# The loads of u move from SyncE's queue to ScalarE's, four steps ahead

**Profiler page.** The page is one execution under the profiler, slowest core; times in us unless marked ns, Lnnn a source line. Parts: engine busy times, 40 slices in busy tenths (PEclk is TensorE's granted clock), DMA queues, the critical chain, the costliest instruction groups (busy, mean ns, idle before and its releaser), DMA issues. The chain is left out here.

```text
span 9518.7 us, 146253 instructions
## 1 busy us (share of the span) xinstructions
PE 6790.7 (71%) x43074; PEld 2754.0 (29%) x43074; DVE 7227.4 (76%) x7063; ACT 5479.8 (58%) x11302; POOL 6176.8 (65%) x4103
## 2 busy tenths in 40 slices
PE   5677767677767776776666777776776577777888
PEld 1222222222222222222222222222222345543333
DVE  6888888888888888888888888888887455555555
ACT  4566666666666666666666666666665344443333
POOL 4788877778877777777778787878886322220000
PEclk7777777777777777777777777778776555567988
DMA  5777777777777777777777777777776333330000
GB/s 168 235 263 250 254 253 243 254 253 252 254 248 251 250 249 252 251 250 251 243 248 253 250 247 253 255 245 257 254 254 213 92 94 93 93 93 14 8 7 7
DMA packets 984053, 1940.52 MB, mean 204 GB/s; under 512 B 588360, under 2 KB 671309, under 8 KB 983197
## 3 DMA queue, kind: packets, MB, share of 16 engines
q1 hardware_dynamic: 983197, 1930.48, 61.9%
HBM read 1459.34 MB, written 438.45 MB: 199 GB/s over the span
## 5 line engine op out<-in xcount | busy, mean ns | idle before, releaser
L700 DVE TENSOR_TENSOR_SCAN h<-ps_d,b_x 128x750 f32<-128x750 f32 (+1 forms) x3584 | 5910.1, 1702 | 1207.4 <-ACT ps_d L607 553.6
L607 ACT ACTIVATE ps_d<-ps_d,decay 128x750 f32<-128x750 f32 (+2 forms) x6144 | 3477.0, 620 | 2418.5 <-PE ps_d L831 2395.0
L737 POOL TENSOR_TENSOR b_x<-b_x,b_in 128x750 f32<-128x750 f32 x2048 | 3294.3, 1647 | 1026.2 <-DMA b_x<-u_rows 841.2
L831 PE MATMUL ps_d<-stack,pick 96*128 96x238 bf16 (+6 forms) x9728 | 2172.4, 337 | 1577.5 <-DVE h L700 1423.4
L740 POOL TENSOR_TENSOR b_x<-b_x,b_in 128x750 f32<-128x750 f32 (+1 forms) x1536 | 2473.8, 1641 | 609.2 <-DMA b_x<-u_rows 607.1
L860 PE MATMUL ps_y<-h,c_out 128*32 128x256 f32 x21504 | 2033.3, 467 | 568.2 <-DVE h L700 347.8
L831 PEld LDWEIGHTS ps_d<-stack,pick 96*128 96x128 bf16 x9728 | 746.9, 105 | 3257.7 <-DVE h L700 2340.6
L625 ACT ACTIVATE y_sb<-ps_y 128x512 f32<-128x512 f32 (+1 forms) x1408 | 825.2, 586 | 214.1 <-PE ps_y L860 205.5
L860 PEld LDWEIGHTS ps_y<-h,c_out 128*32 128x32 f32 x21504 | 507.0, 121 | 1429.4 <-issue 820.0
L1266 POOL TENSOR_TENSOR root<-root,power 96x2 f32<-96x2 f32 x128 | 89.3, 698 | 757.0 <-DVE root L993 757.0
L1607 DVE TENSOR_TENSOR weighted<-ps_m,active 128x375 f32<-128x375 f32 x512 | 258.1, 545 | 310.5 <-ACT active L1489 304.9
(11 more groups left out here) (158 smaller groups left out, 5626.0 us busy)
## 6 DMA issues: line engine op xcount, KB each, us to landing
b_x<-u_rows SPq DMA_DIRECT2D x1536, 750.0 KB, 5.7
y_scratch<-y_sb SPq DMA_DIRECT2D x384, 768.0 KB, 7.1
b_x<-u_rows SPq DMA_DIRECT2D x256, 748.0 KB, 5.8
spread<-rel_sc SPq DMA_DIRECT2D x128, 423.0 KB
y_scratch<-y_sb SPq DMA_DIRECT2D x128, 384.0 KB, 5.7
pos<-spread SPq DMA_DIRECT2D x128, 280.5 KB
stack<-part SPq DMA_DIRECT2D x192, 93.8 KB, 3.4
y_nat<-y_scratch SPq DMA_DIRECT2D x1024, 12.0 KB, 3.2
```

The costliest lines, as they stand in the source:

```text
L607: last = act.activation(d, d, ACT.Exp, scale=decay[:, stage, e:e + 1])
L700: dve.tensor_tensor_scan(h[:, g % 2, place * wide:(place + 1) * wide], ps_d[:, d_slot(stage, s), 0:wide], b_x[:, slot, half:half + wide], ...
L737: last = pool.tensor_tensor(b_u, b_u, b_in[0][:, 0:n], ALU.mult)
L831: last = pe.matmul(to[:, a:b], pick[:, r, :], stack[stage][:, q, a - j * n:b - j * n], start=True, stop=True)
```

**Timings so far.**

- time, median of 3 runs: 9520.58 us (9520.3 to 9522.16)
- the profiled execution: its time, its span: 9520.55 us, 9518.7 us
- mean granted TensorE clock: 0.74 of full speed
- busy: VectorE, GpSimd, ScalarE: 7227.4, 6176.8, 5479.8 us
- DMA, mean over the span: 204 GB/s
- loads of u, all from SP: 1536 of 750 KB and 256 of 748 KB
- issue to landing of a load, median: 5.7 us (5.8 us for those of 748 KB)

**Task.**

```python
def _ssm_layer(x, A_log, Dp, W_dbc, W_dt, b_dt):      # x: (64, 750 | 375 | 187, 64)
    A = -jnp.exp(A_log)                               # 64 features x 64 states
    dbc = jnp.einsum('ble,ce->blc', x, W_dbc)
    delta, Bm, Cm = jnp.split(dbc, [DT_RANK, DT_RANK + N_STATE], axis=-1)
    delta = jax.nn.softplus(jnp.einsum('blr,er->ble', delta, W_dt) + b_dt)
    dA = jnp.exp(delta[..., None] * A)
    dBx = (delta * x)[..., None] * Bm[:, :, None, :]
    _, hs = jax.lax.associative_scan(combine, (dA, dBx), axis=1)   # h = h * dA + dBx
    y = jnp.einsum('blen,bln->ble', hs, Cm)
    return y + Dp * x

for i in range(3):
    x = _ssm_layer(x, A_log[i], D[i], W_dbc[i], W_dt[i], b_dt[i])
    if i < 2:
        x = mean of neighbouring positions (the length is halved)
```

**Modification.**

`load_u`, which waits for the slot (and, for the first step of a layer, for u in DRAM) and then issues the DMA, is moved from SP to ScalarE. It stands in ScalarE's order where the plan has it, between decays, copies of y and steps of the chain. `U_LEAD`, the number of steps by which the plan puts a load ahead of the step that uses it, goes from 6 to 4. Slots, sizes and waits of the loads are the same.

```diff
@@ -30,7 +30,7 @@
 LEAD = 1
 U_STEPS = 2
 U_SLOTS = 4
-U_LEAD = U_STEPS * U_SLOTS - 2
+U_LEAD = 4
 FETCH_LAG = (6, 6, 5)
 NO_MEMORY = 2.0 ** 80
 LEAST_DECAY = 1e-20
@@ -430,21 +430,6 @@
                 to = u_rows[kind][b].rearrange("(q r) l -> r q l", q=GROUPS)
                 sp.dma_start(to, t_decay[64 * b:64 * b + 64, 0:n]).then_inc(u_stored, 16)
 
-        def load_u(i, stage, s):
-
-            slot = s // U_STEPS % U_SLOTS
-            in_dram = fixed(sp, stacks_before(i, "keep2" if stage == 0 else "keep1") * (16 * STORE_DMAS))
-            free = fixed(sp, before(i, stage, STEPS) + s - U_STEPS * (U_SLOTS - 1))
-            if s == 0:
-                sp.wait_ge(u_stored, in_dram)
-            if due(free):
-                sp.wait_ge(scanned, free)
-            wide = U_STEPS * EPS[stage] * LENGTHS[stage]
-            rows = u_rows[stage]
-            frm = bass.AP(tensor=rows.tensor, offset=rows.offset + s * EPS[stage] * LENGTHS[stage],
-                          ap=[[0, E], [E * LENGTHS[stage], 2], [1, wide]])
-            sp.dma_start(b_x[:, slot, 0:wide], frm).then_inc(u_loaded[slot], 16)
-
         def store_set(i, stage, g, w):
 
             s0, s1 = 6 * w, min(6 * w + 6, SEGS[stage])
@@ -502,8 +487,6 @@
                         store_set(i - lag, stage, g, c // 6)
                 elif what[0] == "fetch":
                     load_y(i - what[2], what[1], what[3])
-                elif what[0] == "load":
-                    load_u(i - what[2], what[1], what[3])
                 elif what[0] == "chain" and what[2][0] == "ustore":
                     store_u(i, what[1])
                     if what[1] == 2 and runs(i, 0):
@@ -607,6 +590,21 @@
                 last = act.activation(d, d, ACT.Exp, scale=decay[:, stage, e:e + 1])
             last.then_inc(decay_ready, 1)
 
+        def load_u(i, stage, s):
+
+            slot = s // U_STEPS % U_SLOTS
+            in_dram = fixed(act, stacks_before(i, "keep2" if stage == 0 else "keep1") * (16 * STORE_DMAS))
+            free = fixed(act, before(i, stage, STEPS) + s - U_STEPS * (U_SLOTS - 1))
+            if s == 0:
+                act.wait_ge(u_stored, in_dram)
+            if due(free):
+                act.wait_ge(scanned, free)
+            wide = U_STEPS * EPS[stage] * LENGTHS[stage]
+            rows = u_rows[stage]
+            frm = bass.AP(tensor=rows.tensor, offset=rows.offset + s * EPS[stage] * LENGTHS[stage],
+                          ap=[[0, E], [E * LENGTHS[stage], 2], [1, wide]])
+            act.dma_start(b_x[:, slot, 0:wide], frm).then_inc(u_loaded[slot], 16)
+
         def copy_y(i, stage, g, bank):
             n = g * SETS[stage] + bank // 3
             if bank % 3 == 0:
@@ -628,6 +626,8 @@
             for what in iteration_plan(i):
                 if what[0] == "main":
                     decay_of_step(i, what[1], what[2])
+                elif what[0] == "load":
+                    load_u(i - what[2], what[1], what[3])
                 elif what[0] == "seg":
                     _, stage, lag, g, c = what
                     if c % 2 == 1 or c == SEGS[stage] - 1:
```

**Estimate beforehand.** VectorE's scans were taken to set the pace, about 226 us per iteration; 12 us saved less 5 us added gave 7 us over 32 iterations, about 220 us, hence 9300 us, 8 times in 10 between 9060 and 9640 us.

**Effect.** New time over old: 0.9639, so faster.

The changed kernel takes 9180.17 us (median of 4 runs, 9166.24 to 9193.09) against 9521.37 us (median of 4 runs of the kernel before, 9520.3 to 9531.64). The ratio is 0.9639, 95% interval 0.9622 to 0.9656: 341 us, 3.6% faster.

The account below looks back on a forecast made before the run.

Parts of the forecast that it names:

- The queueing on SP: State space stage: loads of u leave SP's line, so 12 of VectorE's 20.5 us per iteration behind GpSimd go.
- The place in ScalarE's order: ScalarE reaches each load of u about when its slot comes free, so the shorter lead costs little.
- The cost on ScalarE: 56 issues of about 0.52 us, 29 us per iteration; first layer hides them, 5 us per iteration shows in the second.
- Both terms: Per iteration: 12 us less waiting behind GpSimd, 5 us more for issues on ScalarE; net 7 us.
- The rival: ScalarE's waits delay loads: GpSimd's wait falls only 4 us, 12.5 us added, 8.5 us lost per iteration, 9790 us; slower: 0.36.

**Why the prediction was right, and where one step was off.**

**The main cause.** Before, SP issued everything in one line, and a few loads of u per iteration stood in it behind bursts of other issues: 16 reloads of y and the turn of the loop, its jump back to the start of the body (13.3 us late in the iteration looked at), or 8 reloads, 2 stores of u, 2 loads of x and 6 stack copies at the end of layer 0. Those loads landed after VectorE needed their products. With only SP's order changed (its bursts spread over the steps), the loads still on SP and on its queue, the kernel took 9299.33 us, 231 us less than before; with the loads on ScalarE's queue but held to SP's old line it took 9608.09 us, part of which is the decays that ScalarE could not make while it was held. So for 231 of the 341 us it is shown that the line which the loads left is the cause, and not the queue that they got. For the other 110 us this is read from the traces: a load took a mean of 6.04 us from issue to landing before and 6.03 us after, and what the reordered SP line still lost stood behind its loop's turn.

**The queueing on SP.** The prediction let 12 of the 20.5 us per iteration that VectorE waited for GpSimd go. Over the long stretch 14.2 of 19.4 us went. Right, and well sized. But the prediction put the lateness on every group of reloads. The trace puts 17.1 of the 19.4 us at three places, the turn of the loop and the ends of layers 0 and 2; in mid-layer 0 the bursts cost 0.2 us, and spreading them there alone moved the time by 0.15%. There a burst of 8 issues takes about 3.9 us, and at no place was a load more than 1.4 us late on average; the load behind two bursts and the loop's turn was 14.6 us late on average.

**The place in ScalarE's order.** The prediction said that ScalarE reaches a load about when its slot comes free, so the shorter lead costs little. That held: the median time from the slot's being free to the issue is 0.03 us, and the mean fell from 1.63 to 0.88 us. By the kernel, with a lead of 4 the decay behind a load needs the same scan to end as the load does, since `ps_d` is a ring of three, so the load's wait adds little. The two halves of the change need each other: the lead of 4 on SP took 9655.59 us, the lead of 6 on ScalarE 11711.6 us, since ScalarE then stood at a load until a scan had ended, before the decay that VectorE wanted next.

**The cost on ScalarE.** This is the step that was mis-sized. The prediction charged 0.52 us of ScalarE's time per issue, and 5 us per iteration on the path. VectorE's wait for ScalarE rose by 2.2 us. The issues are not shown to be its reason: with 56 further ones per iteration, of tiny DMAs, VectorE waited 1.6 us more for ScalarE and 1.9 us less for GpSimd, and the time stayed at 9188.43 us. An issue runs beside ScalarE's arithmetic. What came instead is in good part a new wait, 112.9 us in 27 instances from 1000 to 6800 us (0.9 us before): ScalarE at a copy of y, until an earlier store from the same half of `y_sb` has landed.

```profile
ACT y_sb L623 <- DMA y_scratch<-y_sb: 112.9, 27, 6.2
```

That is 4.2 us of ScalarE's time per iteration, once in each, at its end. In all 27 the scan that follows, the last of the iteration, stood idle behind the decay made after this copy; at that scan VectorE's wait for ScalarE rose from 1.05 to 2.44 us per iteration. Another 1.3 us came at steps 6 to 9 of layer 0, and 0.5 us less elsewhere. This is read from the traces; no run took the copy's wait away.

**The sum.** Forecast were 7 us per iteration and about 220 us; it was 12.0 us per iteration in mid-run. Both terms erred to the same side, so nothing cancelled: 2.2 us more came back from GpSimd's wait, and 2.8 us less was paid on ScalarE. Over the 30 full iterations, from the scan at 431.1 us before and 439.1 us after, the mean went from 228.7 to 217.4 us, 337 us in all (6859.6 less 6522.5 us); 8 us were lost ahead of them and 3 us behind them, 1 us came from what follows the last scan, and that makes the 327 us by which the two profiled spans differ. The rival, loads that ScalarE's own waits make late, came about only in small part with the lead of 4: the first load behind ScalarE's loop turn was still 8.9 us late on average, but VectorE's wait for GpSimd over all loads fell to 5.2 us per iteration. With the lead of 6 ScalarE did lose its time at the loads, but the loads were not late: the decays were.

**The page that bears on it.** The Trainium skill, in "DMA: Bandwidth & Descriptors", section "Issuing engines are not separate DMA queues", says that DMAs of several engines interleave on the same 16 DMA engines and that issuing from more than one saves only the sequencer's time, usually small beside the DMA. The loads agree with the first half, a mean landing of 6.03 us on two queues and 6.04 us on one. On the size the measurement decides: 341 us, of which 231 us came with SP's order alone. Other transfers did not keep their times: the median landing of the 768 KB stores of y went from 7.1 to 4.7 us, and that of the stack copies of 93.8 KB from 3.4 to 7.5 us. In the kernel before they were:

```profile
y_scratch<-y_sb SPq DMA_DIRECT2D x384, 768.0 KB, 7.1
...
stack<-part SPq DMA_DIRECT2D x192, 93.8 KB, 3.4
```

Why they moved was not tested.

**What to carry to other kernels.**

A DMA issue of half a microsecond is cheap, but a queue's issues stand in a line that is kept in order. Look, load by load, at the time from "may be issued" to "is issued": a median of 0.03 us hid a 90th percentile of 6.3 us, and 17.1 of 19.4 us of stall per iteration came from three places, where bursts, waits for other data and the loop's turn met. The Trainium skill's "Perfetto Trace Analysis", section "DMA Optimizations", suggests one engine for inputs and another for outputs, above all with loops. This change is a step that way (the reloads of y and the loads of x stayed with the stores on SP), and it gave 341 us. But an engine that also computes must meet the load where its own next work would wait for the same condition anyway (9180 us), or it trades the wait for a worse one (11712 us).

**What the runs showed of the hardware that was not expected.**

The turn of a loop can leave a hole in an engine's instructions that is far longer than the branch. SP's instructions of the loop's line in the kernel before (ns min/median/max, first and last start in us):

```profile
L380 SPq COMPARE_BRANCH  x2: 57/58/58, 3158.0 to 3386.3; - x2
...
L380 SPq FUSED_REGOPS  x2: 47/47/47, 3160.5 to 3389.1; - x2
```

Each branch takes 58 ns, and the next instruction starts 2.5 to 2.8 us later; on ScalarE, after the change, it was 3.1 us from the last activation of the body to the first instruction behind it (3233.5 to 3236.55 us). The Trainium skill, in "Advanced Engine Details and Errata", section "Control Flow Timing", has about 108 ns for a compare and branch; SP's took 58 ns here, and for the turn as a whole the measurement decides. So on SP a load that stands first in a body was issued at least that much later than one that stands last in the body before.

The hole does not come with every turn. After the change SP's loop, without the loads, has it no longer:

```profile
L380 SPq COMPARE_BRANCH  x2: 45/45/45, 3032.9 to 3252.7; - x2
...
L380 SPq FUSED_REGOPS  x2: 83/83/83, 3033.1 to 3253.0; - x2
```

Over the 26 turns from one full loop body to the next it was 2.44 to 2.73 us before, with 326 recorded instructions of SP per iteration, and 0.22 to 0.25 us after, with 211. What decides it was not tested.

And an issue of 0.52 us on ScalarE runs beside its arithmetic: with twice the number of issues the kernel took 9188.43 us instead of 9180.17 us, within the spread of its runs.
